# Two more blocks of a graph layer through the weighted dense matrix

## The chip, the core and the metric

The kernel runs on one core of a Trainium2 chip. The core has a matrix engine (TensorE, PE in the profile; its weight loads are listed apart as PEld), a vector engine (VectorE, DVE), a scalar engine (ScalarE, ACT), a general engine that here issues gathers (GpSimd, POOL) and one that issues plain transfers (SyncE, SP). Each runs its own instruction list in order; semaphores tie the lists together. The metric is the device time of one launch in microseconds.

## What is computed

A graph with 6250 nodes of 128 features and 106,250 edges, sorted by destination. One layer with weighted messages, then two SAGE layers with a mean over the neighbours:

```python
h = relu(layernorm(x))
msg = edge_weight * (h[dst] @ W_i + h[src] @ W_j + edge_attr @ W_e)
x = x + segment_sum(msg, dst) + h @ W_self
h = relu(layernorm(x))
h = relu(mean_over_src(h) @ W1_l.T + b1 + h @ W1_r.T)
x = x + log_softmax(mean_over_src(h) @ W2_l.T + b2 + h @ W2_r.T)
```

`mean_over_src` sums the rows of h at the sources of a node's edges and divides by their number.

## The kernel before

Nodes are padded to 49 blocks of 128 rows. Edges lie in 831 tiles of 128, in 70 groups of 12 tiles. There are four stages.

**Prologue** (the `common_` functions). x is loaded, normalised in seven chunks (`stats`, `scale` on DVE, `apply` on ACT) to H, and H is stored to `h_d`. POOL gathers the windows of records by which the sources of each block are known. DVE checks that the input has the layout that the fast program supposes (lines 381 to 390), sums the result over PE and copies it as `flag` (line 422); in `choose` every engine loads the flag and branches on it.

**Phase 1** (the first layer). For the first 52 groups (NGP) POOL gathers the rows `h_d[src]` into `Dt`, one indirect transfer for each of the 12 tiles (line 852); SP loads the edge attributes beside them; DVE makes `Sw`, one-hot matrices times the edge weight; and `level1` on PE multiplies `Sw` with `Dt` (line 877) and adds up runs of equal destination. `Dt` has three buffers (ND), and POOL's gather of group g waits for `level1` of group g − 3. ACT evicts the result to `Pt`; `block_sum`, `block_flip`, `block_mix`, `block_norm`, `give` and `give_r` make the blocks' results from it.

Between these steps the same stage builds count matrices for the SAGE layers. `hot` on DVE makes one-hot matrices `Rt` and `Jt` for eight windows (an oct), `count` on PE multiplies them, a part being half an oct: four matmuls (line 1235) for each of the 304 parts of blocks 0 to 37, which ACT evicts as bytes to `Cb` (line 1247) and SP stores.

The last 13 blocks (b ≥ BM = 36, the own blocks) get their sources' sum in the first layer in another way, without a gather. For them `hot` also multiplies the one-hots by the edge weight, split into three bf16 parts (`wp`, line 1206), `count` uses three matmuls where a plain part has one (lines 1231 to 1233, 12 for each of 104 own parts), and ACT evicts to the f32 matrix `Mt`. `weigh` then multiplies `Mt` with H in seven steps of seven f32 matmuls for each own block (line 1275). Their edge attributes alone come in the last 20 groups (`Dq`, `level1_q`, line 921). Both kinds of parts are spread evenly over the groups 1 to 47, an own part counted as 1.5.

**The end of phase 1** (1324 to 1362 us) runs the last groups without parts.

**Dense phase** (the two SAGE layers). For blocks 0 to 37 the stored counts are loaded in units (`Ut`), cast from bytes to fp32r by DVE (line 1352) or ACT (line 1354) into a ring of four buffers `Kt`, and multiplied with the high and the low part of h (`dense`, line 1419). A unit is half of a tile group, of four or three source blocks. The other eleven blocks use gathered rows (`Dg`, line 1458).

The order of each engine's list comes from a counter of ticks: each step of the program adds its parts (`pe=`, `dve=`, ...) at the present tick plus a lag for that kind (`LAG`), and a list is sorted by it.

Of the kernel before, what the change touches and what calls it, by code (L numbers as in the profile page):

```python
# [36 lines left out]
NVS = 2  # L37
VB = 8
BG = 38
BM = 36  # L40
NPQ = 6
KW = BM // 4
NKW = 13 - KW
# [145 lines left out]
def build(nc, A, out):  # L189
# [23 lines left out]
    with ctx:  # L213
# [154 lines left out]
        def common_dve(e):  # L368
            e.memset(ones[:, :], 1.0).then_inc(s_dc, 1)
            chain[0] += 1  # L370
            e.wait_ge(s_ld, 32)
            thr = con[:, CTHR:CTHR + NWC]
            cand = chk[:, KC:KC + NWC * NCAND].rearrange("p (k c) -> p k c", c=NCAND)
            link(e, e.tensor_tensor(cnd[:, :, :], cand, thr.unsqueeze(2).broadcast_to([128, NWC, NCAND]), ALU.is_lt))
            link(e, e.tensor_reduce(cnt[:, :], cnd[:, :, :], AX.X, ALU.add))
            link(e, e.scalar_tensor_tensor(c1f[:, :], cnt[:, :], -1.0, con[:, CT0:CT0 + NWC], ALU.add, ALU.add))
            link(e, e.tensor_scalar(c1f[:, :], c1f[:, :], 0.0, None, ALU.max))
            e.tensor_copy(c1i[:, :], c1f[:, :]).then_inc(s_c1, 1)
            e.tensor_tensor(wv[:, 0:13], cnt[:, :], con[:, CC1:CC1 + NWC], ALU.is_lt)
            e.tensor_tensor(wv[:, 13:26], cnt[:, :], con[:, CC2:CC2 + NWC], ALU.is_gt)  # L380
            e.scalar_tensor_tensor(wv[:, 26:29], chk[:, KL:KL + 3], -31.0, chk[:, KF:KF + 3], ALU.add, ALU.is_gt)
            e.tensor_tensor(wv[:, 29:30], chk[:, KG:KG + 1], con[:, CLB:CLB + 1], ALU.is_lt)
            e.tensor_tensor(wv[:, 30:31], chk[:, KH:KH + 1], con[:, CUB:CUB + 1], ALU.is_gt)
            link(e, e.tensor_tensor(ck1[:, 0:831], chk[:, KA:KA + 831], chk[:, KA + 1:KA + 832], ALU.is_gt))
            e.tensor_reduce(wv[:, 31:32], ck1[:, 0:831], AX.X, ALU.add)
            e.tensor_scalar(ck2[:, 0:831], chk[:, KA:KA + 831], 2, None, ALU.arith_shift_right)
            link(e, e.tensor_scalar(ck3[:, 0:831], chk[:, KB:KB + 831], 2, None, ALU.arith_shift_right))
            link(e, e.tensor_tensor(ck1[:, 0:831], ck2[:, 0:831], ck3[:, 0:831], ALU.is_equal))
            link(e, e.tensor_reduce(wv[:, 32:33], ck1[:, 0:831], AX.X, ALU.add))
            e.tensor_reduce(vt[:, :], wv[:, 0:33], AX.X, ALU.add).then_inc(s_v, 1)  # L390

            def stats(c):
                i = c % 2
                e.wait_ge(s_xc[c], 16)
                for b in range(7):
                    last = e.bn_stats(st[:, i, b, :], H[:, 7 * c + b, :])
                link(e, last)
                for b in range(7):
                    last = e.bn_aggr(mv[:, i, b, :], st[:, i, b, :])
                link(e, last)  # L400
                e.tensor_scalar(ve[:, i, :], mv[:, i, :, 1], EPS, None, ALU.add).then_inc(s_ve, 1)

            def scale(c):
                i = c % 2
                e.wait_ge(s_sq, c + 1)
                link(e, e.reciprocal(rs[:, i, :], sd[:, i, :]))
                link(e, e.tensor_tensor(tm[:, i, :], rs[:, i, :], rs[:, i, :], ALU.mult))
                link(e, e.tensor_tensor(tm[:, i, :], tm[:, i, :], ve[:, i, :], ALU.mult))
                link(e, e.tensor_scalar(tm[:, i, :], tm[:, i, :], -0.5, 1.5, ALU.mult, ALU.add))
                if c >= 2:  # L410
                    e.wait_ge(s_ln, c - 1)
                link(e, e.tensor_tensor(rs[:, i, :], rs[:, i, :], tm[:, i, :], ALU.mult))
                e.scalar_tensor_tensor(nm[:, i, :], mv[:, i, :, 0], -1.0, rs[:, i, :], ALU.mult, ALU.mult)\
                    .then_inc(s_rs, 1)

            stats(0)
            for c in range(7):
                if c + 1 < 7:
                    stats(c + 1)
                if c == 1:  # L420
                    e.wait_ge(s_vp, 1)
                    e.tensor_copy(flag[0:1, 0:1], ps[2][0:1, 0:1]).then_inc(s_flag, 1)
                scale(c)
                if c == 2:
                    e.wait_ge(s_rf, 16 * NWC)
                    link(e, e.tensor_tensor(rcm[:, :, :], rows[:, :, :],
                                            thr.unsqueeze(2).broadcast_to([128, NWC, 128]), ALU.is_lt))
# [354 lines left out]
        def flip_weights():  # L782
            bank = hand(2, s_te, 9)

            def pe(e):
                bank(e)
                for k in range(NKW):
                    last = e.transpose(ps[2][:, 128 * k:128 * k + 128], wewr[:, k, :, 2].bitcast(F32), ident)
                last.then_inc(s_tt, 1)

            def dve(e):
                o = 32 * BM - 128 * KW
                T = [128, NMW, 2]
                e.wait_ge(s_tt, 9)
                link(e, e.tensor_copy(wp[:, 0, :, :], ps[2][:, o:o + NMW].unsqueeze(2).broadcast_to(T)))
                link(e, e.tensor_tensor(wre[:, :], ps[2][:, o:o + NMW], wp[:, 0, :, 0], ALU.subtract))
                e.sem_inc(s_te, 1)
                link(e, e.tensor_copy(wp[:, 1, :, :], wre[:, :].unsqueeze(2).broadcast_to(T)))
                link(e, e.tensor_tensor(wre[:, :], wre[:, :], wp[:, 1, :, 0], ALU.subtract))
# [340 lines left out]

        def give_r(L, b):
            m = turn_of[L, b]
            o = (0, 3)[L]
            bank = hand(o, s_pq, m + 1)

            def pe(e):
# [41 lines left out]
        def hot(i):  # L1188
            k, mine = octs[i]

            def dve(e):
# [8 lines left out]
                if mine:  # L1200
                    m = k - 4 * BM
                    if m >= 2:
                        e.wait_ge(s_cm, 2 * (octs.index((k - 2, True)) + 1))
                    own = R[:, 8 * (i % 2):8 * (i % 2) + 8, :]
                    for part, to in ((1, RW[:, m % 2, 0, :, :]), (2, RW[:, m % 2, 1, :, :]), (0, own)):
                        e.tensor_tensor(pairs(to), pairs(own), each(wp[:, part, 8 * m:8 * m + 8, :], 64), ALU.mult)  # L1206
                if i >= NJ:
                    e.wait_ge(s_cm, 2 * (i - NJ + 1))
                e.tensor_tensor(pairs(Jt[:, i % NJ, :, :]), every(ip, 8), each(keyT[:, 8 * k:8 * k + 8, :], 98),  # L1209
# [103 lines left out]

        unit_by = ["act" if t % 5 in (1, 3) else "dve" for t in range(4 * NI)]
        unit_nth = [unit_by[:t + 1].count(unit_by[t]) for t in range(4 * NI)]

        def unit_done(e, t):
# [645 lines left out]
```

## Time and profile before

| | |
|---|---|
| three runs | 2094.42, 2108.08 (median), 2131.87 us |
| the profiled execution | 2098.9 us, of which the span is 2096.8 |
| its mean granted TensorE clock | 0.83 of full speed |
| PE busy | 1400.4 us (67%) |
| DVE busy | 1055.4 us (50%) |
| POOL busy | 1045.3 us (50%) |
| ACT busy | 720.7 us (34%) |

Busy times are of executed instructions; an engine that waits for a semaphore is idle, and the profile names what ended the wait ("remote" is a releaser that it couldn't name, "issue" a wait for nothing that it shows). In a row of a table of windows the stretch and its length come first, then the busy us of PE, PEld, DVE, ACT and POOL with the number of instructions in brackets, then the granted TensorE clock, the busy share of the DMA engines and GB/s. With a line chosen, only PE's and PEld's columns are there. An f32 matmul leaves two records.

### The profile page before, as it was taken

To read this page: it belongs to the slowest core of one execution; us is meant where nothing else is said; L and a number is where in the kernel's file an instruction comes from. 1 tells how busy PE (TensorE), PEld (TensorE's weight loads), DVE (VectorE), ACT (ScalarE), POOL (GpSimd) and SP (SyncE) were. 2 spreads that over 40 slices of the span, in tenths; PEclk is the share of its full clock that TensorE was granted. 3 is DMA by queue.
4 is the path that set the end of the run, shared out by engine and by line. 5 is a ranking of instruction groups with operands and counts; after the bars stand their busy time and mean duration, and the time that the engine had idled before them with its cause. 6 is when DMAs were issued, how large, how long until landed. Compare 5 with 4: busy or idle time off the path is not lost.

```text
span 2096.8 us, 27420 instructions
## 1 busy us (share of the span) xinstructions
PE 1400.4 (67%) x9615; PEld 1102.1 (53%) x9615; DVE 1055.4 (50%) x2116; ACT 720.7 (34%) x1202; POOL 1045.3 (50%) x1044
## 2 busy tenths in 40 slices
PE   0246675665665667766656755568888887888877
PEld 0134564454554555654545533347666665766656
DVE  6554454445445554645445445344444454555555
ACT  4122333333233333332333444333333343343334
POOL 5755244444443644444444465346666704776760
PEclk9986687777787877876878867788999998988899
DMA  7435233343243433343333354545555655655553
GB/s 230 98 98 166 65 111 102 100 129 104 81 118 93 126 117 106 103 117 100 101 90 97 113 146 121 168 125 163 155 157 142 163 152 146 172 147 159 153 146 110
DMA packets 320511, 266.99 MB, mean 127 GB/s; under 512 B 32330, under 2 KB 297957, under 8 KB 320373
## 3 DMA queue, kind: packets, MB, share of 16 engines
q1 hardware_dynamic: 272708, 189.44, 30.9%
q0 software_dynamic: 33552, 69.34, 13.1%
q10 hardware_dynamic: 14112, 6.43, 1.1%
q8 instruction: 80, 1.31, 0.3%
q14 instruction: 59, 0.48, 0.1%
HBM read 212.08 MB, written 53.00 MB: 126 GB/s over the span
## 4 chain that ended last, share of the span: by engine, by line
PE 50%; another core or an unknown queue 21%; issue 13%; DVE 9%; ACT 5%; DMA 1%; SPq 0%; ACTq 0%; DVEq 0%
PE pc L1419 20%; PE ps L1275 6%; PE pc L1235 5%; PE ps L877 4%; PE ps L968 3%; ACT Cb L1247 2%; PE pc L1233 2%; PE ps L1493 2%; DVE Jt L1209 2%; PE pc L1231 1%; PE pc L1232 1%; PE pc L1614 1%; PE ps L1149 1%; DVE Rt L1198 1%
## 5 line engine op out<-in xcount | busy, mean ns | idle before, releaser
L852 POOL DMA_INDIRECT Dt<-h_d,idx x624 | 609.9, 977 | 683.1 <-PE ps L877 492.6
L1458 POOL DMA_INDIRECT Dg<-g_d,idx x390 | 409.1, 1049 | 292.7 <-issue 109.1
L1419 PE MATMUL pc<-Kt,hi 128*128 128x512 f32 (+1 forms) x980 | 413.8, 425 | 22.7 <-issue 19.5
L1419 PE MATMUL pc<-Kt,lo 128*128 128x512 f32 (+1 forms) x980 | 393.9, 404 | 1.4 <-issue 1.3
L1247 ACT ACTIVATE Cb<-pc 128x784 uint8<-128x784 f32 x304 | 243.9, 823 | 270.9 <-remote 163.5
L1235 PE MATMUL pc<-Jt,Rt 128*128 128x196 bf16 x1216 | 179.1, 284 | 202.1 <-ACT Cb L1247 114.8
L1352 DVE CAST Kt<-Ut 128x2048 fp32r<-128x2048 uint8 (+3 forms) x168 | 235.6, 1409 | 63.1 <-PE pc L1419 37.4
L1235 PEld LDWEIGHTS pc<-Jt,Rt 128*128 128x128 bf16 x1216 | 115.9, 109 | 256.5 <-issue 236.7
L1419 PEld LDWEIGHTS pc<-Kt,hi 128*128 128x128 f32 x980 | 201.5, 206 | 68.7 <-issue 29.0
L1419 PEld LDWEIGHTS pc<-Kt,lo 128*128 128x128 f32 x980 | 200.5, 205 | 38.0 <-issue 2.7
L1209 DVE TENSOR_TENSOR Jt<-ps,keyT 128x1568 bf16<-128x1568 bf16 x204 | 196.7, 969 | 44.5 <-remote 25.7
L1354 ACT ACTIVATE Kt<-Ut 128x1536 fp32r<-128x1536 uint8 (+3 forms) x112 | 181.5, 1622 | 78.1 <-PE pc L1419 49.6
L1275 PE MATMUL ps<-Mt,H 128*128 128x128 f32 x1274 | 186.4, 309 | 11.3 <-issue 11.3
L1275 PEld LDWEIGHTS ps<-Mt,H 128*128 128x128 f32 x1274 | 178.5, 223 | 14.9 <-issue 14.4
L1247 ACT ACTIVATE Mt<-pc 128x784 f32<-128x784 f32 x104 | 85.2, 824 | 246.1 <-remote 119.2
L1231 PE MATMUL pc<-Jt,Rt 128*128 128x196 bf16 x416 | 114.7, 276 | 51.9 <-ACT Mt L1247 45.9
L1206 DVE TENSOR_TENSOR RW<-Rt,wp 128x1024 bf16<-128x1024 bf16 x104 | 67.3, 689 | 145.7 <-PE pc L1233 89.5
L1198 DVE TENSOR_TENSOR Rt<-ps,remT 128x2048 bf16<-128x2048 bf16 x102 | 124.1, 1216 | 28.4 <-remote 14.2
L877 PE MATMUL ps<-Dt,Sw 128*32 128x257 f32 x1248 | 102.2, 470 | 52.7 <-issue 17.6
L1156 DVE TENSOR_TENSOR rt<-ps,bia 128x128 f32<-128x128 f32 x98 | 28.4, 290 | 190.6 <-remote 123.2
L1232 PE MATMUL pc<-Jt,RW 128*128 128x196 bf16 x416 | 113.9, 274 | 7.2 <-issue 7.2
L1233 PE MATMUL pc<-Jt,RW 128*128 128x196 bf16 x416 | 114.1, 274 | 6.1 <-issue 6.1
(155 smaller groups left out, 1659.5 us busy)
## 6 DMA issues: line engine op xcount, KB each, us to landing
Ut<-c_d SPq DMA_DIRECT2D x126, 448.0 KB
Dt<-in_ea SPq DMA_DIRECT2D x208, 192.0 KB
c_d<-Cb SPq DMA_DIRECT2D x38, 784.0 KB
Dq<-in_ea SPq DMA_DIRECT2D x77, 192.0 KB
Dt<-h_d,idx POOLq DMA_INDIRECT x624
g_d<-ht ACTq DMA_DIRECT2D x98, 64.0 KB
r_d<-rt SPq DMA_DIRECT2D x98, 64.0 KB
sp<-g_d SPq DMA_DIRECT2D x14, 448.0 KB
```

The costliest lines, as they stand in the source:

```text
L852: e.indirect_dma_start(Dt[:, s, t, 0:128], None, h_d, bass.IndirectOffsetOnAxis(idx[:, c:c + 1], 0))\
L877: last = e.matmul(ps[0][32 * i:32 * i + 32, 0:257], Sw[:, s, t, :], Dt[:, s, t, :], start=(j == 0), stop=(j == 2), skip_group_check=True)
L1198: link(e, e.tensor_tensor(pairs(R), every(ip[:, 0:128], 16), each(remT[:, 8 * k:8 * k + 16, :], 64), ALU.is_equal))
L1209: e.tensor_tensor(pairs(Jt[:, i % NJ, :, :]), every(ip, 8), each(keyT[:, 8 * k:8 * k + 8, :], 98), ALU.is_equal).then_inc(s_jr, 1)
L1233: last = e.matmul(dst, RW[:, m % 2, 1, w, :], J, start=False, stop=True)
L1235: last = e.matmul(dst, own, J, start=True, stop=True)
L1247: e.activation(dst.rearrange("p q (w d) -> p w q d", d=4), src.rearrange("p w (q d) -> p w q d", d=4), ACT.Copy).then_inc(s_ce, 1)
L1275: last = e.matmul(ps[2][:, 0:128], H[:, q, :], Mt[:, q, :], start=(q == 0), stop=(q == NB - 1))
L1352: e.tensor_copy(dst, src).then_inc(s_kv, 1)
L1354: e.activation(dst, src, ACT.Copy).then_inc(s_ka, 1)
L1419: last = e.matmul(pc[:, k % 2, 0:n], part[:, q, :], Kt[:, t % NK, j - q0, 0:n], start=(x == 0 and t % 2 == 0 and j == 0 and part is hi), s ...
L1458: e.indirect_dma_start(Dg[:, s, t, :], None, (g1_d, g2_d)[L], bass.IndirectOffsetOnAxis(idx[:, c:c + 1], 0)).then_inc(s_gg[s], 16)
```

## The change

BM goes from 36 to 34: blocks 34 and 35 become own blocks, so there are 15. NGP goes from 52 to 49 groups and the groups of `level1_q` from 20 to 23; the windows gathered with weights from 4 to 5 and those without from 9 to 8 (KW, NKW). The Dt gathers go from 624 to 588, own parts from 104 to 120, `weigh` steps from 91 to 105; the 304 plain parts stay. All parts lie in groups 1 to 44 where they lay in 1 to 47.

The casts alternate between ACT and DVE. ACT has all halves of four source blocks, DVE all of three; before, ACT had two casts in five, of both sizes.

The weight parts that `hot` multiplies by are copied, 32 windows at a time, from `wp` in SBUF to a free stretch of the PSUM bank ps3 and read from there. `give_r` of the second SAGE layer uses bank ps2 for that reason. The transposes of the weights in `flip_weights` are cut to the columns that are used.

The checks and the copy of the flag stand behind the last `scale` of the prologue.

```diff
-BM = 36
+BM = 34
...
+        wpp = ps[3][:, :].bitcast(BF16)[:, 512:704].rearrange("p (a w two) -> p a w two", w=32, two=2)
...
+            def checks():
+                e.scalar_tensor_tensor(wv[:, 26:29], chk[:, KL:KL + 3], -31.0, chk[:, KF:KF + 3], ALU.add, ALU.is_gt)
...
+                e.tensor_reduce(vt[:, :], wv[:, 0:33], AX.X, ALU.add).then_inc(s_v, 1)
...
-                if c == 1:
-                    e.wait_ge(s_vp, 1)
-                    e.tensor_copy(flag[0:1, 0:1], ps[2][0:1, 0:1]).then_inc(s_flag, 1)
                 scale(c)
...
+            checks()
+            e.wait_ge(s_vp, 1)
+            e.tensor_copy(flag[0:1, 0:1], ps[2][0:1, 0:1]).then_inc(s_flag, 1)
...
-                    last = e.transpose(ps[2][:, 128 * k:128 * k + 128], wewr[:, k, :, 2].bitcast(F32), ident)
+                    a, z = max(32 * BM - 128 * (KW + k), 0), min(32 * NB - 128 * (KW + k), 128)
+                    o = 128 * (KW + k) + a - 32 * BM
+                    last = e.transpose(ps[2][:, o:o + z - a], wewr[a:z, k, :, 2].bitcast(F32), ident[a:z, a:z])
...
-            o = (0, 3)[L]
+            o = (0, 2)[L]
...
+                    if m % 4 == 0:
+                        pair = wp[:, :, 8 * m:8 * m + 32, :].rearrange("p a w two -> p a (w two)").bitcast(F32)
+                        link(e, e.tensor_copy(ps[3][:, 256:352].rearrange("p (a w) -> p a w", w=32), pair))
                     for part, to in ((1, RW[:, m % 2, 0, :, :]), (2, RW[:, m % 2, 1, :, :]), (0, own)):
-                        e.tensor_tensor(pairs(to), pairs(own), each(wp[:, part, 8 * m:8 * m + 8, :], 64), ALU.mult)
+                        e.tensor_tensor(pairs(to), pairs(own), each(wpp[:, part, 8 * (m % 4):8 * (m % 4) + 8, :], 64), ALU.mult)
...
-        unit_by = ["act" if t % 5 in (1, 3) else "dve" for t in range(4 * NI)]
+        unit_by = [("act", "dve")[t % 2] for t in range(4 * NI)]
```

Three places of the order of instructions show how it moves. The first is PE's list late in phase 1, one group from its `level1` to the next, the last that holds parts; `pc<-Jt,Rt` is a plain part (four matmuls), `ps<-Pt,OH` a block's sum. Before:

```order
L877 MATMUL ps<-Dt,Sw 32x257 x12
L1235 MATMUL pc<-Jt,Rt 128x196 x4
L968 MATMUL ps<-Pt,OH 128x257 x4
L1235 MATMUL pc<-Jt,Rt 128x196 x8
L1002 MATMUL ps<-con,AB 128x128 x2
L1002 MATMUL ps<-con,H 128x128
L1235 MATMUL pc<-Jt,Rt 128x196 x12
L1030 MATMUL ps<-W,Tb 128x256
L1032 MATMUL ps<-W,Tb 128x128
L1033 MATMUL ps<-W,Tb 128x128
L1235 MATMUL pc<-Jt,Rt 128x196 x16
L877 MATMUL ps<-Dt,Sw 32x257 x12
```

And after the change:

```order
L881 MATMUL ps<-Dt,Sw 32x257 x12
L1242 MATMUL pc<-Jt,Rt 128x196 x4
L972 MATMUL ps<-Pt,OH 128x257 x4
L1242 MATMUL pc<-Jt,Rt 128x196 x12
L1006 MATMUL ps<-con,AB 128x128 x2
L1006 MATMUL ps<-con,H 128x128
L1242 MATMUL pc<-Jt,Rt 128x196 x8
L1034 MATMUL ps<-W,Tb 128x256
L1036 MATMUL ps<-W,Tb 128x128
L1037 MATMUL ps<-W,Tb 128x128
L1242 MATMUL pc<-Jt,Rt 128x196 x20
L881 MATMUL ps<-Dt,Sw 32x257 x12
```

The group holds 11 plain parts (44 matmuls) in place of 10, with the same block steps between them.

The second is DVE's list at its first own oct in phase 1, where the one-hots `Rt` are multiplied by the three weight parts (`wp`). Before:

```order
L1198 TENSOR_TENSOR Rt<-ps,remT 128x2048
L1206 TENSOR_TENSOR RW<-Rt,wp 128x1024 x2
L1206 TENSOR_TENSOR Rt<-Rt,wp 128x1024
L1209 TENSOR_TENSOR Jt<-ps,keyT 128x1568
L1206 TENSOR_TENSOR RW<-Rt,wp 128x1024 x2
```

After the change:

```order
L1202 TENSOR_TENSOR Rt<-ps,remT 128x2048
L1211 COPY ps<-wp 128x96
L1213 TENSOR_TENSOR RW<-Rt,ps 128x1024 x2
L1213 TENSOR_TENSOR Rt<-Rt,ps 128x1024
L1216 TENSOR_TENSOR Jt<-ps,keyT 128x1568
L1213 TENSOR_TENSOR RW<-Rt,ps 128x1024 x2
```

One copy to PSUM stands ahead of the products, once for four octs, and the products read `ps`.

The third is DVE's list in the prologue. Before, the checks stand ahead of all of the normalisation:

```order
L380 TENSOR_TENSOR wv<-cnt,con 128x13
L381 SCALAR_TENSOR_TENSOR wv<-chk 128x3
L382 TENSOR_TENSOR wv<-chk,con 128x1
L383 TENSOR_TENSOR wv<-chk,con 128x1
L384 TENSOR_TENSOR ck<-chk 128x831
L385 TENSOR_REDUCE wv<-ck 128x1
L386 TENSOR_SCALAR ck<-chk 128x831
L387 TENSOR_SCALAR ck<-chk 128x831
L388 TENSOR_TENSOR ck<-ck 128x831
L389 TENSOR_REDUCE wv<-ck 128x1
L390 TENSOR_REDUCE vt<-wv 128x1
```

After the change they stand behind its last row (`nm`), with the flag right behind them:

```order
L416 SCALAR_TENSOR_TENSOR nm<-mv,rs 128x7
L384 SCALAR_TENSOR_TENSOR wv<-chk 128x3
L385 TENSOR_TENSOR wv<-chk,con 128x1
L386 TENSOR_TENSOR wv<-chk,con 128x1
L387 TENSOR_TENSOR ck<-chk 128x831
L388 TENSOR_REDUCE wv<-ck 128x1
L389 TENSOR_SCALAR ck<-chk 128x831
L390 TENSOR_SCALAR ck<-chk 128x831
L391 TENSOR_TENSOR ck<-ck 128x831
L392 TENSOR_REDUCE wv<-ck 128x1
L393 TENSOR_REDUCE vt<-wv 128x1
L434 CAST flag<-ps 1x1
```

The ten checks and the flag moved past seven chunks of normalisation.

## Rows read from the trace of the kernel before

**Rows 1.** table of windows by stage (columns: PE, PEld, DVE, ACT, POOL, clock, DMA)
```profile
110.00:1324.00 1214.00, 767.51 (x6183) 615.39 (x6187) 611.69 (x1265) 413.41 (x716) 559.45 (x576) 0.77 0.38 110
1362.00:2097.00 735.00, 599.97 (x3238) 467.95 (x3238) 367.37 (x612) 268.12 (x401) 409.12 (x390) 0.90 0.55 149
```
**Rows 2.** waits of POOL, 200 to 1300 us: total, times, longest
```profile
POOL Dt L852 <- PE ps L877: 458.7, 41, 24.4
```
**Rows 3.** table of windows, from one level1 start to the next
```profile
1238.74:1261.66 22.92, 13.48 (x85) 8.79 (x84) 10.37 (x21) 9.68 (x17) 11.52 (x12) 0.65 0.41 118
1323.94:1340.05 16.11, 5.73 (x38) 3.07 (x38) 2.41 (x4) 3.69 (x8) 9.96 (x11) 0.71 0.87 253
```
**Rows 4.** table of windows, L1235 alone (two rows), L1275 alone (third)
```profile
1238.74:1261.66 22.92, 6.38 (x41) 3.94 (x40) 0.65 0.41 118
892.00:918.50 26.50, 5.81 (x40) 3.82 (x40) 0.76 0.44 132
892.00:918.50 26.50, 6.74 (x42) 6.39 (x42) 0.76 0.44 132
```
**Rows 5.** timeline near 1258 us: start, duration, instruction [idle before <-releaser]
```profile
1255.21 0.81 PE L1235 MATMUL pc<-Jt,Rt 128*128 128x196 bf16 x4 [1.38 <-ACT Cb L1247]
1255.77 0.94 POOL L852 DMA_INDIRECT Dt<-h_d,idx  x1 [0.30 <-issue]
1259.24 1.54 ACT L1247 ACTIVATE Cb<-pc 128x784 uint8<-128x784 f32 x2 [4.17 <-remote]
1260.21 1.53 PE L1235 MATMUL pc<-Jt,Rt 128*128 128x196 bf16 x8 [4.18 <-ACT Cb L1247]
1261.66 0.66 PE L877 MATMUL ps<-Dt,Sw 128*32 128x257 f32 x4
```
**Rows 6.** groups by line and form: count | busy us, mean ns | idle
```profile
L877 PE MATMUL ps<-Dt,Sw 128*32 128x257 f32 x1248 | 102.2, 470 | 52.7 <-issue 17.6 <-ACT Pt L887 16.3 <-DVE x L1047 10.1
L1232 PEld LDWEIGHTS pc<-Jt,RW 128*128 128x128 bf16 x416 | 45.4, 109 | 7.4 <-issue 4.9
L1275 PEld LDWEIGHTS ps<-Mt,H 128*128 128x128 f32 x1274 | 178.5, 223 | 14.9 <-issue 14.4
```
**Rows 7.** groups by line and form, DVE one-hot builds
```profile
L1206 DVE TENSOR_TENSOR RW<-Rt,wp 128x1024 bf16<-128x1024 bf16 x104 | 67.3, 689 | 145.7 <-PE pc L1233 89.5 <-remote 48.2 <-issue 7.5
L1209 DVE TENSOR_TENSOR Jt<-ps,keyT 128x1568 bf16<-128x1568 bf16 x204 | 196.7, 969 | 44.5 <-remote 25.7 <-PE pc L1235 16.2
```
**Rows 8.** groups by line and form, casts and the weight loads behind
```profile
L1352 DVE CAST Kt<-Ut 128x2048 fp32r<-128x2048 uint8 x76 | 94.2, 1240 | 42.8 <-PE pc L1419 26.2 <-remote 14.9 <-issue 1.6
L1352 DVE CAST Kt<-Ut 128x1536 fp32r<-128x1536 uint8 x74 | 129.1, 1746 | 16.0 <-PE pc L1419 9.2 <-issue 6.0 <-DMA Ut<-c_d 0.8
L1354 ACT ACTIVATE Kt<-Ut 128x2048 fp32r<-128x2048 uint8 x50 | 95.3, 1907 | 36.1 <-PE pc L1419 22.5 <-issue 11.5 <-DMA Ut<-c_d 2.1
L1354 ACT ACTIVATE Kt<-Ut 128x1536 fp32r<-128x1536 uint8 x52 | 76.5, 1475 | 32.9 <-PE pc L1419 18.0 <-remote 14.9
L1419 PEld LDWEIGHTS pc<-Kt,hi 128*128 128x128 f32 x980 | 201.5, 206 | 68.7 <-issue 29.0 <-DVE Kt L1352 3.3 <-ACT Kt L1354 0.7
```
**Rows 9.** timeline of DVE and POOL, prologue and first groups
```profile
7.62 0.16 DVE L381 SCALAR_TENSOR_TENSOR wv<-chk 128x3 f32<-128x3 int32 x1
13.04 0.19 DVE L390 TENSOR_REDUCE vt<-wv 128x1 f32<-128x33 f32 x1
20.88 0.14 DVE L422 CAST flag<-ps 1x1 int32<-1x1 f32 x1
56.67 1.07 POOL L852 DMA_INDIRECT Dt<-h_d,idx  x1 [7.75 <-DMA h_d<-H]
109.80 0.56 DVE L831 TENSOR_TENSOR Sw<-con,drel 128x384 f32<-128x384 f32 x1 [20.07 <-remote]
```
**Rows 10.** table of windows, dense phase without and with gathers
```profile
1680.00:1740.00 60.00, 53.57 (x269) 42.86 (x268) 33.94 (x50) 23.93 (x35) 0.47 (x1) 0.94 0.59 160
1800.00:1860.00 60.00, 51.78 (x268) 39.42 (x268) 32.74 (x54) 23.24 (x33) 43.88 (x40) 0.91 0.61 169
```

More of the change, by code:

```diff
@@ L380, in common_dve @@
             e.tensor_tensor(wv[:, 13:26], cnt[:, :], con[:, CC2:CC2 + NWC], ALU.is_gt)
[L381 to L390, printed above, removed]
+            def checks():
+                e.scalar_tensor_tensor(wv[:, 26:29], chk[:, KL:KL + 3], -31.0, chk[:, KF:KF + 3], ALU.add, ALU.is_gt)
+                e.tensor_tensor(wv[:, 29:30], chk[:, KG:KG + 1], con[:, CLB:CLB + 1], ALU.is_lt)
+                e.tensor_tensor(wv[:, 30:31], chk[:, KH:KH + 1], con[:, CUB:CUB + 1], ALU.is_gt)
+                link(e, e.tensor_tensor(ck1[:, 0:831], chk[:, KA:KA + 831], chk[:, KA + 1:KA + 832], ALU.is_gt))
+                e.tensor_reduce(wv[:, 31:32], ck1[:, 0:831], AX.X, ALU.add)
+                e.tensor_scalar(ck2[:, 0:831], chk[:, KA:KA + 831], 2, None, ALU.arith_shift_right)
+                link(e, e.tensor_scalar(ck3[:, 0:831], chk[:, KB:KB + 831], 2, None, ALU.arith_shift_right))
+                link(e, e.tensor_tensor(ck1[:, 0:831], ck2[:, 0:831], ck3[:, 0:831], ALU.is_equal))
+                link(e, e.tensor_reduce(wv[:, 32:33], ck1[:, 0:831], AX.X, ALU.add))
+                e.tensor_reduce(vt[:, :], wv[:, 0:33], AX.X, ALU.add).then_inc(s_v, 1)
             def stats(c):
@@ L787, in pe @@
                 for k in range(NKW):
[L788 removed]
+                    a, z = max(32 * BM - 128 * (KW + k), 0), min(32 * NB - 128 * (KW + k), 128)
+                    o = 128 * (KW + k) + a - 32 * BM
+                    last = e.transpose(ps[2][:, o:o + z - a], wewr[a:z, k, :, 2].bitcast(F32), ident[a:z, a:z])
                 last.then_inc(s_tt, 1)
             def dve(e):
[L792 removed]
                 T = [128, NMW, 2]
                 e.wait_ge(s_tt, 9)
[L795 to L796 removed]
+                link(e, e.tensor_copy(wp[:, 0, :, :], ps[2][:, 0:NMW].unsqueeze(2).broadcast_to(T)))
+                link(e, e.tensor_tensor(wre[:, :], ps[2][:, 0:NMW], wp[:, 0, :, 0], ALU.subtract))
                 e.sem_inc(s_te, 1)
```

## The prediction

> **What bounds the kernel now.** I first cut the span by stage with the table of windows [rows 1]. Phase 1 (110 to 1324 us, the first layer with the counts) keeps no engine full: TensorE (PE) 767 of 1214 us, VectorE (DVE) 612, GpSimd (POOL) 559, ScalarE (ACT) 413. The dense phase (1362 to 2097 us) is PE's, 600 of 735. The change removes work from phase 1 and adds other work there, so the question is what sets the pace of phase 1.
>
> The wait list of POOL answers half of it [rows 2]: between 200 and 1300 us POOL stands 459 us behind level1 on PE (41 waits), because a gather needs the Dt buffer that level1 has read. A group's own gathers are 12 of 0.94 us with 0.30 between them, 15 us [rows 5]. So a group cycle, level1 to level1, is 15 us of gathers and then a wait for PE.
>
> Windows with level1 starts as edges give the cycle's make-up [rows 3, 4]. One with 10 plain parts (40 matmuls of L1235, 41 with a straggler) lasts 22.9 us. One behind the last part, whose 38 matmuls are level1's 24 records and 14 of block steps, lasts 16.1 us, little over its gathers. One with 10 plain parts and three weigh steps (42 records of L1275, two for an f32 matmul) lasts 26.5 us. So a cycle costs 16.1 fixed, (22.9 − 16.1)/10 = 0.68 per plain part and (26.5 − 22.9)/3 = 1.2 per weigh step. Yet PE is busy only 13.5 of the 22.9 us.
>
> The timeline shows why idle PE time doesn't hide the parts [rows 5]. PE ends a part at 1256.02 us; ACT, which has nothing else to do, begins its eviction at 1259.24, behind an unnamed releaser, after the group's last gather (1255.77 + 0.94), and only then does PE go on, at 1260.21, straight into level1 at 1261.66. While gathers run, PE's results reach ACT and DVE late; what piles up is done after the gathers, one part after another. I take this as the mechanism: gathers and PE work partly exclude each other, so a removed group saves nearly its gather time and an added part costs nearly its PE time.
> The Trainium skill (SBUF — State Buffer, Who interferes with whom) states the contrary, that PE and ACT never wait on anyone. By it only PE's own times would count, which is rival B; the trace disagrees where ACT starts 3.2 us behind the part that it evicts, with nothing of its own to do.
>
> **The change, part by part.**
> *Three groups fewer* (52 to 49: 36 gathers, 36 level1 matmuls, their slots and sums): −3 × 16.1 = −48 us. Bounds: a whole cycle, −3 × 22.9 = −69 (rival A), or level1 alone, 102.2/52 = 2.0 us per group [rows 6], −6 (rival B).
> *Sixteen own parts more* (104 to 120; 12 matmuls each, an f32 eviction). A load of such a matmul is 109 ns [rows 6], so 12 × 0.109 = 1.3 us. Below: the 0.68 of a plain part; above: both together, 2.0. I take 1.3: +21 us (11 to 32).
> *Fourteen weigh steps more* (91 to 105, seven f32 matmuls each). PE pays 178.5/91 = 1.96 us per step in weight loads [rows 6]; in a cycle it was 1.2. Below 0, since PE has idle time in a cycle; above 1.96. I take 1.2 less something, as the added steps lie mostly in cycles whose gathers leave PE idle: 1.0, +14 us (0 to 27).
> *Three groups of level1_q more* (20 to 23): as many matmuls as level1 with half its columns (129 for 257), so between half of its 2.0 us and all; I take 1.3 each, +4 us (0 to 6).
> The parts now lie over 44 and not 47 groups: a late plain cycle holds 11 parts where 10 stood. That is counted already: the same parts at 0.68 in fewer cycles.
> Phase 1: −48 + 21 + 14 + 4 = −9 us. With the mechanism kept and all prices at their ends: −48 + 11 = −37 to −48 + 32 + 27 + 6 = +17.
>
> *Weights in PSUM.* DVE builds RW and Rt by L1206 from weights in SBUF at 0.689 us per 1024 columns (0.67 ns each); the nearest row with a PSUM operand is Jt, which reads ps and takes 0.969 for 1568 (0.62 ns each) [rows 7]. So the new form should cost the same. The 15 copies of 96 columns are each below 0.69 us, under 10 us over the stage; DVE is busy half of phase 1 [rows 1] and the copy stands right ahead of an own oct's builds, so it costs nothing on the path unless PE already waits for Jt; 0 (0 to +5).
> The Trainium skill (VectorE: DVE Perf Modes, The perf-mode tier table) puts a tensor_tensor with any PSUM operand at its slowest mode, half the speed of bf16 in SBUF; by it each of the 180 builds would take about twice as long, which is rival C. The Jt row disagrees: bf16 with a PSUM operand at the speed of the SBUF form.
>
> *Casts.* ACT took 50 four-wide halves (1.907 us) and 52 three-wide (1.475), DVE 76 four-wide (1.240) and 74 three-wide (1.746) [rows 8]. Now ACT has all 126 four-wide and DVE all 126 three-wide: ACT 240 for 172 us, DVE 220 for 223. ACT goes from 268 to 336 of 735 us in the dense phase, DVE stays near 367 [rows 1]. A pair of units has 735/140 = 5.3 us of PE time; 1.9 fits. PE's weight load waits 3.3 us for DVE's casts and 0.7 for ACT's in all [rows 8], so there is nothing to win: 0 (−4 to +10).
>
> *Checks last.* DVE's ten checks (7.62 to 13.23 us) and the flag copy (20.88) go behind the last scale. POOL's first gather began at 56.67, after the store of h_d [rows 9]. The stages ahead start 5.5 us earlier, but a wait for gathered rows gives most of that back, so the last scale ends as before, near 48, the checks near 53.5, and the flag comes at 54. POOL then has to load and test it; with 5 us for that, my guess, it begins at 59: +2 us (0 to +5). The tables that DVE makes next come up to 5 us later, which is hidden: its first slots of a later group started at 109.80, 20 us behind its own work and behind the first 36 gathers, which from 56.67 on need 36 × 1.24 = 45 us [rows 9]. Without that cover the 5 us count.
> *The other moves* (record windows by 8 and 5 gathers for 9 and 4, `give_r` on ps2, shorter transposes) have equal counts or lie off the path: 0.
>
> Sum: −9 + 2 = −7 us. The profiled execution took 2098.9 us (span 2096.8), so 2092 us on its own time. It lies 9 us under the median of the runs shown and 4 above the fastest; I keep 2092 for the forecast.
>
> **Rivals.**
> A, *faster*: the pace is whole cycles. If the added parts fall into PE's idle 9 us of a cycle (22.9 − 13.5), three cycles of 22.9 go and nothing comes back: 2098.9 − 69 + 2 = 2032. For it: PE's idle share [rows 3]. Against it: the 16.1 us cycle shows that parts cost time, and the late cycles now hold 11.
> B, *slower*: gathers take nothing from PE. Then phase 1 is PE's chain, with its waits for ACT: only 3 × 2.0 = 6 us go, and 21 + 27 + 4 = 52 come, all by PE's loads: +46, +2 for the checks, so 2147. It decides if the lateness in [rows 5] is not the gathers'. For it: in the dense phase PE gets through 268 matmuls in 60 us beside 40 gathers and 269 beside one [rows 10]. Against it: ACT's late start [rows 5], and that casts and stores there don't hang on each result at once.
> C, *slower*: PSUM operands double DVE's builds: 180 × 0.69 = +124 us of DVE, half of it hidden as DVE is idle half of phase 1: 2092 + 62 = 2154.
> D, *no gain*: ACT's four-wide casts come late for PE: 52 units longer by 0.43 us, up to +22 us, with ACT's other dense work behind them: 2092 + 10 to 22 = 2102 to 2114.
>
> **How the numbers follow.** Main case 0.67; its own range is 2098.9 − 37 − 4 = 2058 to 2098.9 + 17 + 5 + 5 + 10 = 2136, the upper end only with every price at its worst. A 0.12; B 0.06; C 0.02; D 0.13. The predicted time is the main case's, 2092 us. A range for 8 in 10 takes the main case and D and leaves out A, B and C, 2 in 10 together: 2055 to 2130. Faster or slower by over 2% (42 us, about what a measurement of this kernel can tell from no change) needs under 2057 or over 2141: A with a little of the main case, 0.14; B and C, 0.08; the rest 0.78.
>
> **What would show it.** In the profile after: the number of Dt gathers is 588, and POOL's waits behind level1 in the same stretch are fewer in number but no shorter in the mean if the mechanism holds; plain cycles with 11 parts last 23.6 us (16.1 + 11 × 0.68), against 22.9 by A. Own parts: PE time by L1231 to 1233's successors grows by 16/104. RW builds stay at 0.69 us, 1.2 to 1.4 by C. PE's waits for casts stay under 10 us, over 15 by D. POOL's first gather is at 57 to 62 us. The dense phase begins at about 1355 us (1362 before). If it begins after 1385, gathers cost PE nothing and B holds; if before 1320, A does.

## The result

The changed kernel takes 2182.17 us in the median, the kernel before 2113.18 us on the same chips; the ratio is 1.0341, with a 95% interval of 1.0284 to 1.0399. The ratio is taken from the fast executions alone, as some of either kernel fall in a slower state, so it is not the quotient of the two medians. The change makes the kernel slower by 3.4%. The forecast was 2092 us with a range to 2130, so the time lies outside it.

The page of the profile after, busy time by engine:

```profile
span 2190.9 us, 28264 instructions
PE 1435.8 (66%) x10002; PEld 1138.8 (52%) x10002; DVE 1078.5 (49%) x2139; ACT 799.8 (37%) x1248; POOL 966.2 (44%) x1008
```

The table of windows of the kernel after, first phase 1, then the dense phase (columns as in [rows 1]):

```profile
110.00:1353.00 1243.00, 784.35 (x6571) 640.81 (x6567) 640.02 (x1316) 422.34 (x734) 517.38 (x540) 0.79 0.37 105
1393.00:2191.00 798.00, 618.37 (x3235) 479.25 (x3235) 358.79 (x581) 336.00 (x426) 370.97 (x390) 0.87 0.51 137
```

The first dense matmul starts at 1392.9 us where it started at 1362.4: 30 us were lost in phase 1, where 9 were to be won. From the first to the last dense matmul it takes 785 us where it took 721: 64 us were lost there, where nothing was to change. PE does little more work (1435.8 us for 1400.4) and waits more.

The 30 and 64 us are read from one profiled execution of each kernel, which lie 94 us apart where the medians lie 69 apart. In the traces of the experiments below a dense phase that no edit touched takes 720 to 758 us, on several chips, and behind a phase 1 that none touched the first dense matmul starts at 1359 to 1377 us. So the time of a stage in one trace is good to some 10 or 20 us, the ratios are good to about half a per cent, and where the two differ the ratio decides.

POOL's waits of the kernel after, 200 to 1300 us, the row that answers to [rows 2]:

```profile
POOL Dt L856 <- PE ps L881: 532.5, 39, 27.8
```

There are fewer waits and they are longer, 13.7 us in the mean for 11.2, which is the sign that was named for the mechanism. The groups by line and form of the kernel after, for the builds, casts and weight loads of [rows 7, 8], and for POOL's gathers:

```profile
L856 POOL DMA_INDIRECT Dt<-h_d,idx x588 | 570.3, 970 | 752.2 <-PE ps L881 572.8 <-issue 174.1 <-remote 5.4
L1465 POOL DMA_INDIRECT Dg<-g_d,idx x390 | 371.0, 951 | 392.3 <-PE ps L1500 166.8 <-issue 109.1 <-DMA g_d<-ht 108.0
L1361 ACT ACTIVATE Kt<-Ut 128x2048 fp32r<-128x2048 uint8 x126 | 239.7, 1906 | 112.5 <-remote 60.4 <-PE pc L1426 42.7 <-issue 9.2
L1359 DVE CAST Kt<-Ut 128x1536 fp32r<-128x1536 uint8 x126 | 219.6, 1746 | 60.9 <-PE pc L1426 39.6 <-remote 18.6 <-issue 2.4
L1426 PEld LDWEIGHTS pc<-Kt,hi 128*128 128x128 f32 x980 | 206.6, 211 | 80.7 <-issue 28.9 <-ACT Kt L1361 9.5 <-DVE Kt L1359 4.9
L1213 DVE TENSOR_TENSOR RW<-Rt,ps 128x1024 bf16<-128x1024 bf16 x120 | 76.9, 681 | 158.4 <-PE pc L1240 157.7
```

Each operation has the duration that was forecast: the products from PSUM 0.681 us (0.689 from SBUF), the casts 1.906 and 1.746 us. The weight loads wait 14 us for casts, 10 more than before, which doesn't make 64. What changed beside the counts is in POOL's two rows. Before, these rows read

```profile
L852 POOL DMA_INDIRECT Dt<-h_d,idx x624 | 609.9, 977 | 683.1 <-PE ps L877 492.6 <-issue 175.2 <-DMA h_d<-H 7.7
L1458 POOL DMA_INDIRECT Dg<-g_d,idx x390 | 409.1, 1049 | 292.7 <-issue 109.1 <-DMA g_d<-ht 103.5 <-PE ps L1493 60.0
```

A gather of the dense phase became shorter, 0.951 us for 1.049, and POOL now waits 167 us for PE there where it waited 60. The timeline of the kernel after shows how PE waits beside such gathers (columns as in [rows 5]; line 1442 takes a finished chunk out of PSUM, line 1621 multiplies it):

```profile
1462.95 0.40 PE L1426 MATMUL pc<-Kt,lo 128*128 128x512 f32 x1
...
1466.15 0.94 POOL L1465 DMA_INDIRECT Dg<-g_d,idx  x1 [0.30 <-issue]
1467.40 0.95 POOL L1465 DMA_INDIRECT Dg<-g_d,idx  x1 [0.30 <-issue]
1469.10 0.42 DVE L1442 COPY aT<-pc 128x256 f32<-128x256 f32 x1 [6.66 <-remote]
...
1469.58 0.79 PE L1621 MATMUL pc<-W,aT 128*128 128x128 f32 x2 [6.23 <-DVE aT L1442]
```

The chunk is done at 1463.35 us (1462.95 + 0.40). DVE, idle, takes it at 1469.10, 0.75 us behind the end of the last gather of a run. That is the lateness of [rows 5], now in the dense phase, and PE stands still for 6.2 us.

### The profile page after: what moved, and what is told of

Its sections match the earlier page's. It is cut to its first block and busy times, and to the rows that moved or that the text cites. A ratio compares the mean times of both kernels' runs of the same rounds, so it can differ in the third digit from the quotient of the medians.

```text
span 2190.9 us, 28264 instructions
## 1 busy us (share of the span) xinstructions
PE 1435.8 (66%) x10002; PEld 1138.8 (52%) x10002; DVE 1078.5 (49%) x2139; ACT 799.8 (37%) x1248; POOL 966.2 (44%) x1008
## 5 line engine op out<-in xcount | busy, mean ns | idle before, releaser
L856 POOL DMA_INDIRECT Dt<-h_d,idx x588 | 570.3, 970 | 752.2 <-PE ps L881 572.8
L1465 POOL DMA_INDIRECT Dg<-g_d,idx x390 | 371.0, 951 | 392.3 <-PE ps L1500 166.8
L1361 ACT ACTIVATE Kt<-Ut 128x2048 fp32r<-128x2048 uint8 (+1 forms) x140 | 254.4, 1820 | 123.1 <-remote 65.2
L1359 DVE CAST Kt<-Ut 128x1536 fp32r<-128x1536 uint8 (+1 forms) x140 | 229.6, 1642 | 64.8 <-PE pc L1426 43.5
L1282 PE MATMUL ps<-Mt,H 128*128 128x128 f32 x1470 | 214.8, 309 | 17.8 <-issue 17.2
L1282 PEld LDWEIGHTS ps<-Mt,H 128*128 128x128 f32 x1470 | 205.7, 224 | 22.3 <-issue 21.8
L1254 ACT ACTIVATE Mt<-pc 128x784 f32<-128x784 f32 x120 | 98.4, 823 | 262.8 <-PE pc L1240 202.9
L1213 DVE TENSOR_TENSOR RW<-Rt,ps 128x1024 bf16<-128x1024 bf16 x120 | 76.9, 681 | 158.4 <-PE pc L1240 157.7
L1240 PE MATMUL pc<-Jt,RW 128*128 128x196 bf16 x480 | 127.8, 266 | 5.6 <-issue 5.6
L1239 PE MATMUL pc<-Jt,RW 128*128 128x196 bf16 x480 | 127.7, 266 | 4.2 <-issue 4.2
L1633 DVE SCALAR_TENSOR_TENSOR ut<-pc,invc,rl 128x128 f32<-128x128 f32 x98 | 34.0, 347 | 176.9 <-issue 79.8
```

The costliest lines, as they stand in the source:

```text
L856: e.indirect_dma_start(Dt[:, s, t, 0:128], None, h_d, bass.IndirectOffsetOnAxis(idx[:, c:c + 1], 0))\
L1240: last = e.matmul(dst, RW[:, m % 2, 1, w, :], J, start=False, stop=True)
L1254: e.activation(dst.rearrange("p q (w d) -> p w q d", d=4), src.rearrange("p w (q d) -> p w q d", d=4), ACT.Copy).then_inc(s_ce, 1)
L1282: last = e.matmul(ps[2][:, 0:128], H[:, q, :], Mt[:, q, :], start=(q == 0), stop=(q == NB - 1))
L1359: e.tensor_copy(dst, src).then_inc(s_kv, 1)
L1361: e.activation(dst, src, ACT.Copy).then_inc(s_ka, 1)
```

## The experiments

Each ratio is against the kernel before on the same chip, with its 95% interval.

**One part of the change at a time.** Four kernels, each the kernel before with one part.

```diff
-        unit_by = ["act" if t % 5 in (1, 3) else "dve" for t in range(4 * NI)]
+        unit_by = [("act", "dve")[t % 2] for t in range(4 * NI)]
```

> The kernel before with the split of the casts alone: ACT all four-wide halves, DVE all three-wide. Theory C (the casts): the trace after starts its dense phase 30 us later and then needs 785 us where 721 were needed from the first to the last matmul of line 1419; that whole second part, about 63 us, comes from the split, so this kernel is about 60 us slower than before (ratio 1.03), with the dense matmuls over about 780 us. Rival R (the rest): the two blocks leave less slack or another start, and the split costs at most the 10 us that were forecast; ratio 1.00 to 1.005 and about 725 us.

Measured: 1.0238 (1.0196 to 1.0281); the dense phase takes 780 us. The casts alone cost about 50 us.

```diff
-BM = 36
+BM = 34
```

(with the transposes cut as in the change)

> The changed kernel with the two further own blocks alone: the old split of the casts, weights read from SBUF, checks ahead. Theory C: the dense phase is as before (about 721 us), and phase 1 is what the blocks make of it. If gathers and parts exclude each other as forecast, the first dense matmul is at about 1355 us, ratio 0.995; if the added parts weigh more than the three groups, as the start at 1393 of the trace after suggests, it is at 1380 to 1393 us and the ratio 1.01 to 1.015.

Measured: 0.9963 (0.9927 to 1.0), the first dense matmul at 1347.7 us. That is some 8 us, as forecast, though the interval just reaches no change at all.

```diff
-                        e.tensor_tensor(pairs(to), pairs(own), each(wp[:, part, 8 * m:8 * m + 8, :], 64), ALU.mult)
+                        e.tensor_tensor(pairs(to), pairs(own), each(wpp[:, part, 8 * (m % 4):8 * (m % 4) + 8, :], 64), ALU.mult)
```

(with the copy to PSUM and the other bank for `give_r`)

> The kernel before with the weight parts copied to PSUM and read from there alone (13 copies, 156 products). The trace after has these products at 0.68 us, as before, so by the forecast nothing changes: ratio 0.998 to 1.003, first dense matmul at 1362 us. Rival: the copy, which waits for its own engine's end ahead of an oct, holds up the one-hots, or a product that reads PSUM leaves the shared side of SBUF free and lets gathers run closer together; then phase 1 ends 10 to 30 us later.

Measured: 1.0115 (1.0076 to 1.0153), the first dense matmul at 1380.2 us. Weights in PSUM cost some 24 us, though a product takes no longer.

```diff
-                if c == 1:
-                    e.wait_ge(s_vp, 1)
-                    e.tensor_copy(flag[0:1, 0:1], ps[2][0:1, 0:1]).then_inc(s_flag, 1)
...
+            checks()
+            e.wait_ge(s_vp, 1)
+            e.tensor_copy(flag[0:1, 0:1], ps[2][0:1, 0:1]).then_inc(s_flag, 1)
```

> The kernel before with the checks and the flag behind the last scale alone. The trace after has the first gather 0.9 us later and the first level1 5.5 us later, but the second level1 at 109.7 and not 110.3 us. So the expectation is 0 to +1 us, ratio 1.000. Rival: the later tables push the first groups, and 5 to 10 us are lost up to the dense phase.

Measured: 0.9959 (0.9922 to 0.9996), a gain of some 9 us that is barely clear of noise and that neither the expectation nor its rival had. Why it gains was not followed up.

The copies without the reads (the products keep `wp`) show which half of the PSUM part costs:

```diff
-                        e.tensor_tensor(pairs(to), pairs(own), each(wpp[:, part, 8 * (m % 4):8 * (m % 4) + 8, :], 64), ALU.mult)
+                        e.tensor_tensor(pairs(to), pairs(own), each(wp[:, part, 8 * m:8 * m + 8, :], 64), ALU.mult)
```

> The copies of the weights to PSUM and the other bank for the last residual, but the products still read the weights from SBUF. Theory S: as before, 0.998 to 1.003, since the reads from PSUM make the loss of 1.0115. Rival P: 1.008 to 1.015.

Measured: 1.0022 (0.9978 to 1.0065). The copies and the bank cost nothing clear of noise; the loss comes with the reads.

**Where the casts cost.** The same stretches of the program, between the same dense matmuls, in tables of windows. In the kernel before, 196 of the 1960 dense matmuls (with what lies between) where no gathers run, then 147 where they do:

```profile
1679.75:1745.49 65.74, 59.17 (x295) 47.24 (x294) 38.58 (x54) 29.13 (x41) 0.72 (x1) 0.95 0.61 166
...
1792.36:1844.44 52.08, 43.74 (x240) 33.63 (x240) 28.64 (x50) 21.23 (x30) 37.75 (x36) 0.93 0.57 157
```

In the kernel with the new split of the casts alone:

```profile
1716.72:1782.32 65.60, 58.81 (x295) 47.09 (x293) 38.10 (x52) 36.55 (x44) 1.22 (x2) 0.95 0.62 166
...
1828.67:1887.29 58.62, 46.71 (x239) 35.52 (x240) 29.65 (x48) 27.00 (x32) 34.10 (x37) 0.88 0.50 141
```

Without gathers (fifth busy column) the split changes nothing, 65.60 for 65.74 us, although ACT is 7 us busier. With gathers it costs 6.5 of 52 us. The same holds for the whole stage: of ten stretches of 196 dense matmuls each, the six with 46 gathers or more lose 52 us by the split, the other four 6 us.

Theory S follows: an unbroken run of gathers keeps PE's results from reaching the other engines; an operation of DVE that holds a gather up breaks the run. In the kernel before, 71 gathers overlap in time with (lie beside) one of DVE's four-wide casts; they take 1.48 us in the mean, the other 319 take 0.95. In the change these casts are gone from DVE. Two rivals: strict alternation of the engines (A), and ACT's load (L).

```diff
-        unit_by = ["act" if t % 5 in (1, 3) else "dve" for t in range(4 * NI)]
+        unit_by = [("dve", "act")[t % 2] for t in range(4 * NI)]
```

> The kernel before with casts alternating as after, but with the sizes swapped: DVE all four-wide halves (1.24 us, the form beside which a gather took 1.5 us), ACT all three-wide (1.475 us). Measured so far: the split of the change alone costs 1.0238, and by the traces all of it lies where POOL gathers; stretches of the dense phase without gathers last the same to 0.4 us. Theory S (held gathers): DVE's fast casts hold the gathers up and PE's results get through in the gaps; then this kernel, with 126 of them and not 76, is as fast as before or faster, ratio 0.98 to 1.00. Theory A (alternation): a strict change of engines makes each cast wait for a late result on both engines, whatever the size; ratio 1.02. Theory L (load): ACT's long casts; this kernel has ACT at 1.475 in place of 1.907, so ratio 1.00 to 1.01.

Measured: 1.0076 (1.0028 to 1.0123). A falls as the whole cause: the alternation is as strict and costs a third. L, which named 1.00 to 1.01, is left. S expected at most 1.00 and missed that too; its trace shows why. The same 147 dense matmuls as above, and the row of the gathers:

```profile
1793.61:1833.93 40.32, 39.77 (x242) 31.31 (x240) 24.66 (x48) 21.86 (x33) 32.51 (x26) 1.00 0.65 188
```

```profile
L1458 POOL DMA_INDIRECT Dg<-g_d,idx x390 | 440.0, 1128 | 279.9 <-issue 114.9 <-DMA g_d<-ht 101.6 <-PE ps L1493 61.7
```

PE runs without a pause, 39.8 of 40.3 us, beside gathers that are held up (1.128 us in the mean). In other stretches PE then waits for the gathers, which have become late: 12.9 us in four waits, where the kernel before has none. So breaks free PE, and too many long ones seem to make the gathers the bound.

```diff
-                for t in range(n):
+                if z < NDG:
+                    e.memset(Dg[:, s, 1:12, :], 0.0).then_inc(s_dz, 1)
+                for t in range(1):
```

> The kernel before with one gather for each group of the dense phase and not up to 12; the other rows stay zero, so the sums of the last eleven blocks are left short. It measures what the gathers cost the dense phase with the old split. If PE's results come late because of gathers, the first dense matmul to the last needs what the gather-free stretches show for the whole, about 40 stretches of 14 to 20 us, 640 to 670 us and not 721, ratio 0.965 to 0.98. If gathers cost nothing there, 721 and 1.00.

> The same one gather for each group, with the split of the casts of the change; the same part of the sums is left short. If the split costs only through gathers (S, or A with late results), this kernel and the one with the old split and one gather agree within 5 us in the dense phase. If ACT's load is the cause (L), the 50 us stay.

Measured: 0.9278 (0.9216 to 0.9339) with the old split and 0.9241 (0.9179 to 0.9302) with the new. The dense phase takes 561 and 564 us. L falls: without the run of gathers ACT's load costs nothing. And the gathers cost the dense phase of the kernel before 160 us, twice what was expected of this run. The dense phase of the kernel before, and with one gather for each group:

```profile
1362.40:2083.90 721.50, 598.02 (x3229) 466.52 (x3227) 360.65 (x589) 261.85 (x387) 409.12 (x390) 0.91 0.55 151
1362.10:1923.20 561.10, 536.65 (x3229) 429.46 (x3227) 356.99 (x589) 261.40 (x387) 39.72 (x36) 0.98 0.55 153
```

PE waits 24 us in place of 123; that is 99 of the 160 us. The other 61 are in its busy time for the same matmuls, 537 for 598 us, at a granted clock of 0.98 for 0.91.

**Breaks made by hand.** A fill of a spare tile on POOL (0.33 us), with a wait for the fill before it, behind every third gather of the dense phase, on top of the new split of the casts:

```diff
+                    if t % 3 == 2:
+                        if rests[0]:
+                            e.wait_ge(s_rest, rests[0])
+                        rests[0] += 1
+                        e.memset(rest[:, :], 0.0).then_inc(s_rest, 1)
```

> The split of the casts of the change (which alone costs 1.0238), and a small fill of a spare tile on POOL behind every third gather of the dense phase, which makes a pause in the run of gathers. Theory S says that the slowdown comes of runs of gathers without a gap: with pauses 20 to 50 of the 50 us come back, ratio 1.00 to 1.015. Theories A and L say that slower gathers can't help: ratio 1.024 or more.

Measured: 1.0054 (1.0016 to 1.0093). Three quarters of the casts' 2.4% come back by giving POOL more to do, which neither A nor L allows.

The same breaks in phase 1, for the kernel with weights in PSUM, and in both phases of the kernel before:

> Weights read from PSUM (which alone cost 1.0115), and a 0.33 us fill on POOL behind every third gather of phase 1. Theory S, carried to phase 1: a product that reads both operands from SBUF holds gathers up (14 of the long gathers before lie beside line 1206), one that reads PSUM doesn't, and the loss is that of gathers that run without a break. Then the pauses bring most of it back: ratio 0.99 to 1.005, first dense matmul before 1370 us (1380 with PSUM alone). Rival P: the copies, the changed bank of the last residual or the products themselves cost it; then the pauses do nothing or less than their effect on the kernel before, 1.008 to 1.02.

> The kernel before with the same pauses in both phases. It is the yardstick for the pauses, and a version that may beat both. Theory S: with DVE's fast casts about, the dense phase has breaks already, so the pauses give little there (721 to 715 us), and some 10 to 20 us in phase 1: ratio 0.985 to 1.00. If pauses only make gathers longer, 195 fills of 0.33 us in phase 1 and the dense phase each push the gathers later and the ratio is 1.00 to 1.02.

Measured: 0.9895 (0.9842 to 0.9949) with PSUM, 0.9775 (0.9694 to 0.9856) without. In the kernel before the first dense matmul comes at 1323 and not 1362 us. Both gain 2.2%, more than S expected of the kernel before (the breaks of the dense phase add little, as 0.9685 and 0.9668 below show). So the reads from PSUM still cost about 1.2% beside these breaks: the run bears S out for phase 1, but it doesn't show that the loss of the reads is of that kind.

Half as many breaks, each longer, in the kernel before:

```diff
-        rest = sb("rest", [128, 256], F32)
+        rest = sb("rest", [128, 512], BF16)
...
-                    if t % 3 == 2:
+                    if t % 6 == 5:
```

> The kernel before with half as many pauses, twice as long: a fill of twice the columns behind every sixth gather, both phases. If the number of breaks counts, half of the gain of the pauses behind every third gather (0.9775) is left, 0.985 to 0.992. If only the total time in which POOL makes no gather counts, it is the same, 0.975 to 0.982.

Measured: 0.9914 (0.9881 to 0.9947), with fills of 0.57 us and not 0.35. The fills take 96 us in all where they took 117, 82%, and 38% of the gain is left: number counts, not the total time of the breaks.

And the whole change with breaks behind every third gather (the five lines above, in both phases; here and below a fill takes 0.43 us):

> The changed kernel as a whole, with a short fill on POOL behind every third gather in both phases. Theory S says that both losses of the change (casts 1.024, reads from PSUM 1.0115) are those of gathers that run without a break. Then pauses bring the changed kernel from 1.034 to 0.98 to 1.00, near the paced kernel before (0.9775) plus what the paced split of casts still cost alone (1.0054): about 0.985. If the two losses are only partly of that kind, 1.005 to 1.02.

Measured: 0.9836 (0.9787 to 0.9886). With breaks the whole change goes from 1.034 to 0.984.

**The useful parts with breaks.** Two more own blocks and the checks last, with the old casts and weights in SBUF; then breaks behind every third gather in phase 1, and in both phases:

> The change without its two costly parts: two further own blocks and the checks last, weights from SBUF, the old split of the casts. The parts alone gave 0.9963 and 0.9959. If they add up, 0.992, and the parts of the change multiply to 0.992 x 1.024 x 1.0115 = 1.028 where the whole measured 1.034; if they share the same saving, 0.996.

> The parts that gained (two own blocks, checks last, which together gave 0.9937) with weights from SBUF and the old split of the casts, and pauses in phase 1 alone. With 0.9937 and what the pauses gave in phase 1 of the kernel before (first dense matmul 1323 and not 1362 us, 0.981): 0.975.

> As the run with the two own blocks, the checks last and pauses in phase 1, but with pauses in the dense phase too. There the old split of casts makes breaks already; S gives the same time within 5 us, 0.972 to 0.978. If pauses make the gathers of the dense phase late, 5 to 15 us more.

Measured: 0.9937 (0.9892 to 0.9982) without breaks, 0.9685 (0.9642 to 0.9728) and 0.9668 (0.9616 to 0.972) with them. This doesn't decide whether the useful parts add up (0.992) or share a saving (0.996), as both lie in the interval. The breaks in phase 1 give a little more than the 0.975 that was expected. Beside the kernel at 0.9668, the changed kernel with the same breaks stands at 0.9836: casts and PSUM still cost 1.7% where they cost 4.1% without breaks (1.0341/0.9937).

Last, breaks behind every second and every gather of phase 1:

```diff
-                    if t % 3 == 2:
+                    if t % 2 == 1:
...
-                    if t % 3 == 2:
+                    if t % 1 == 0:
```

> The version with two own blocks, checks last, weights from SBUF and the old casts, with a break behind every second gather of phase 1 (every third gave 0.9685, and half as many, in the kernel before, left less than half of the gain). If more breaks let more of PE's results through, 0.955 to 0.965; if the gathers now become late themselves (a group takes 12 x 1.24 + 6 x 0.43 = 17.5 us of a cycle of 23 us), 0.968 to 0.98.

> The same with a break behind every gather of phase 1. A group's gathers take 12 x 1.67 = 20 us, close to a whole cycle, so POOL should begin to set the pace: 0.96 to 0.98, better than every second only if PE's lateness is worth more than 5 us of gathers in each group.

Measured: 0.9367 (0.929 to 0.9443), and 0.8421 (0.8381 to 0.8461), 1803 us. Neither expectation came near: the gain grows with each break and is largest when no gather follows another directly. POOL's timeline in this last kernel:

```profile
507.51 0.42 POOL L864 MEMSET rest<- 128x368 bf16 x1
508.10 0.95 POOL L858 DMA_INDIRECT Dt<-h_d,idx  x1 [0.17 <-issue]
509.05 0.42 POOL L864 MEMSET rest<- 128x368 bf16 x1
```

Two group cycles in it, with 11 plain parts and no weigh step, the shortest and the longest of four. Such a cycle lasted 21.9 to 23.6 us in the kernel after, and 22.9 with 10 parts before [rows 3]:

```profile
936.00:948.60 12.60, 9.86 (x89) 6.87 (x88) 12.00 (x28) 10.05 (x20) 11.28 (x17) 1.00 0.72 222
962.49:978.49 16.00, 9.54 (x87) 6.82 (x86) 11.23 (x21) 9.86 (x16) 14.34 (x21) 1.00 0.65 208
```

They are shorter than the 18 us that a group's 12 gathers take, which is possible as POOL may run ahead by up to three buffers.

ACT's waits ahead of its evictions in phase 1, in the kernel before:

```profile
ACT Cb L1247 <- remote: 163.5, 48, 10.7
ACT Mt L1247 <- remote: 119.2, 21, 14.8
```

and in the kernel with a break behind every gather:

```profile
ACT Cb L1258 <- remote: 18.3, 12, 4.4
ACT Mt L1258 <- remote: 4.6, 4, 1.4
```

The late starts of [rows 5] are nearly gone, 283 us of them down to 23. All waits ahead of these evictions, whatever the releaser, fall from 515 to 245 us. POOL's waits for level1 fall with them, in this kernel between 110 and 1050 us to

```profile
POOL Dt L858 <- PE ps L888: 44.5, 23, 5.7
```

and the granted clock of phase 1 rises, from 0.77 before and 0.80 in the version without breaks to 0.91. Phase 1 of the version without breaks, then of the one with a break behind every gather:

```profile
110.00:1348.20 1238.20, 808.45 (x6710) 655.09 (x6702) 649.73 (x1334) 433.11 (x755) 541.73 (x552) 0.80 0.38 111
110.00:1049.00 939.00, 716.32 (x6682) 591.51 (x6681) 653.99 (x1326) 426.92 (x753) 795.23 (x1120) 0.91 0.51 146
```

Of the 299 us between them, 92 are PE's busy time for the same work, at the higher clock, and 207 are waits. This kernel computes the whole reference and beats both. Breaks behind every gather of the dense phase were not tried.

## Why the prediction was wrong

- **Blocks: right in the sum.** It was −9 us of 2099, 0.9957; the run has 0.9963. The terms were not measured one by one, so errors in them may cancel. The late cycles of 11 plain parts, forecast at 23.6 us, take 21.9 to 23.6 in the kernel after, 22.7 in the mean of four. That is no longer than the 22.9 with 10 parts, so the price of 0.68 us for a part is not seen there.
- **"Casts: 0 (−4 to +10)": wrong, +50 us.** This is the larger step that failed. The working asked whether ACT had time for the casts and whether PE waited for them. Both were nearly answered right (14 us of waits where under 10 were named), and the cost came in otherwise: the step took away DVE's 76 fast casts, beside which 71 gathers took 1.48 us and not 0.95, and with them the breaks in which PE's results got out. The loss lies where gathers run, it is gone when the gathers are taken out, and three quarters of it come back with breaks made by hand. Rival D had the place and not the mechanism; it gave 10 to 22 us.
- **"Weights in PSUM: 0 (0 to +5)": wrong, +24 us.** The duration was right, the cover too: the 15 copies took 3.9 us in all, and the copies alone gave 1.0022 (0.9978 to 1.0065). The cost is in reading the weights from PSUM, and its cause stays open. One candidate is again a gather beside the operation. In the kernel before, 57 gathers lie beside a product of line 1206 and take 1.09 us in the mean; with PSUM reads 55 take 0.96. Of the 57, 18 take over 1.1 us, of the 55, 4 do. In the timeline of the kernel before:

```profile
849.91 0.94 POOL L852 DMA_INDIRECT Dt<-h_d,idx  x1 [0.30 <-issue]
850.33 1.28 DVE L1206 TENSOR_TENSOR RW<-Rt,wp 128x1024 bf16<-128x1024 bf16 x2
851.15 1.87 POOL L852 DMA_INDIRECT Dt<-h_d,idx  x1 [0.30 <-issue]
851.53 0.68 DVE L1206 TENSOR_TENSOR Rt<-Rt,wp 128x1024 bf16<-128x1024 bf16 x1
```

  The gather beside two products from SBUF lasts 1.87 us. That the PSUM reads lose their 24 us because such breaks are gone fits, and is not shown: the breaks made by hand did not take the loss away. The Trainium skill (SBUF — State Buffer, Who interferes with whom) states that an instruction of DVE with two SBUF inputs contends with one of GpSimd that reads SBUF, and one with at most one SBUF input doesn't, outside the fast copy modes; the two means agree. Rival C, builds of twice the length, fell: 0.681 us.
- **Checks last, +2 us: wrong in sign, small.** The flag came at 55.3 us and POOL's first gather at 57.57, inside the 57 to 62 that were named, but the time is 0.9959, and no run shows why.
- **The mechanism (gathers keep PE's results back): right, and not carried far enough.** It was used to price a removed group, in phase 1 alone. Applied to the dense phase, from the same rows, it would have asked what breaks a run of gathers there. [rows 10] were read as if gathers cost the dense phase nothing; the run with one gather for each group puts that at 160 us. Rival B falls with every run with breaks, and with the blocks alone. Its sign, a dense phase that begins after 1385 us, came all the same (1392.9) and would have misled: the blocks alone began it at 1347.7, the reads from PSUM alone at 1380.2. The Trainium skill (SBUF — State Buffer, Who interferes with whom) states that PE and ACT never wait on anyone among the consequences of the SBUF ports that engines share. What waits here is the start behind a result, and no trace shows a port in it, so the runs neither bear that rule out nor refute it; to take it for rival B's rule, as the prediction did, was too wide.
- **The sum.** The parts multiply to 0.9937 × 1.0238 × 1.0115 = 1.029, inside the interval of the whole (1.0284 to 1.0399).

What stays open: by what way a run of gathers holds back the results of PE, as no trace shows the releaser; why the granted clock is higher where PE waits less; why the reads from PSUM cost 24 us and the checks last gain 9; whether the fill or the wait behind it makes the break; and what the reads from PSUM cost when every gather is followed by a break.

## What to carry to other kernels

Where gathers on POOL follow each other without anything between, look in the timeline for engines that start late, behind an unnamed releaser, just as a run ends; if they do, put a short operation behind each gather and time it before other tuning (here it was tried behind each gather in phase 1 alone). A faster or off-path operation is not free to take away: ask what it held up, and who profited from that. When a mechanism is found in one stage, price it in every stage that has the same instructions.

## What the hardware showed that was not expected

- 252 us more for POOL (588 fills of 0.43 us) took the version with the useful parts from 0.9937 to 0.8421; without them 12 gathers took some 15 us and a group cycle 27 us in the mean of the groups 5 to 40, with them 18.5 and 20.
- The gain of breaks is not linear in their number: every sixth gather 0.9914 and every third 0.9775 (on the kernel before), every third 0.9685, every second 0.9367, every one 0.8421 (on the version with the useful parts).
- A cast of bytes to fp32r on DVE takes 1.24 us for 2048 columns and 1.75 for 1536 (0.61 and 1.14 ns each), and gathers beside the first take 1.48 us in the mean, beside the second 1.00.
